# Attention scores of two heads in two 64-row tiles, and softmax probabilities normalised on GpSimd

## The chip, the cores and the metric

One Trainium2 chip, all eight NeuronCores, one image of the batch on each core; the cores exchange nothing. The time of a run is the device time of its slowest core in microseconds (us). The figure compared is the median of several runs. In what follows PE is TensorE (its weight loads are listed as PEld), ACT is ScalarE, DVE is VectorE, POOL is GpSimd and SP is SyncE.

## The reference

Four layers run one after the other over an image of 16 x 16 tokens with 192 channels: an attention block (L0), a bottleneck (L1), a Fourier mixer (L2) and a second attention block (L3). The change touches the two attention blocks alone. Each has 12 heads of 16 channels and windows of 14 x 14 tokens. The image is padded to 28 x 28, so that there are four windows: one full one, and three that hold only the last two rows, the last two columns, or the 2 x 2 corner.

```python
y = _ln(x, ln1_g, ln1_b)
y = jnp.pad(y, ((0, 0), (0, pad), (0, pad), (0, 0)))      # 16x16 -> 28x28, then four 14x14 windows
qkv = y.reshape(bw, tok, c) @ qkv_w + qkv_b
q, k, v = (qkv[0], qkv[1], qkv[2])                        # [window*head, 196, 16]
attn = jnp.einsum('bqd,bkd->bqk', q * scale, k)
rel_h = jnp.einsum('bhwc,hkc->bhwk', qr, Rh)
rel_w = jnp.einsum('bhwc,wkc->bhwk', qr, Rw)
attn = attn + bias.reshape(bw * NH, tok, tok)             # rel_h along rows of keys, rel_w along columns
attn = jax.nn.softmax(attn, axis=-1)
out = jnp.einsum('bqk,bkd->bqd', attn, v)                 # heads joined, then @ proj_w + proj_b
x = shortcut + out
y2 = jax.nn.gelu(_ln(x, ln2_g, ln2_b) @ mlp_w1 + mlp_b1, approximate=False) @ mlp_w2 + mlp_b2
return x + y2
```

## The kernel before

The program is written by hand for each engine; every engine runs its list in order and waits on semaphores. All data are fp32. Nothing is scheduled by a planner: the order of work is the order of the calls in the functions `front_*`, `attention_*` and `mlp_*`.

**Front of a block.** After the layer norm, PE computes six logical products for queries and the first half of the keys (`project_half`), then the products of queries with relative positions (`rel_product`), then the second half of the keys and the values (`x_win` times `w_qkv`). ACT and DVE save them with their biases. The relative terms are turned by PE (`turned`) so that for each head there are 28 rows of them.

**One matmul for a head's scores.** `q_img[124, head, token]` holds, for every head, 96 rows of queries of which all but the head's 16 are masked to zero, and under them the 28 rows of relative terms. `k_win[124, half, window, key]` holds 96 rows of keys and 28 rows of ones and zeros that pick the relative terms. So a head's scores are one contraction over 124 rows.

**Units.** The attention runs over 16 units. A full unit is one head: two tiles of 112 queries by 196 keys. There are 12 of these; three units hold the row and column borders of four heads each, and one the corners of all heads. `scores` uses the three PSUM banks `u % 3`. In step `s` of `attention_pe`, PE computes scores of unit `s` and transposes the probabilities of unit `s - 3`. In the same step DVE takes the maxima of unit `s` (L772), inverts the sums of unit `s - 2` (L765) and multiplies its probabilities by the inverses (L778, two instructions for a unit). ACT takes the exponentials with their sums (L853) and saves most transposed units (`save_pt`, L359); DVE saves three of them. Outputs of four heads (`outputs_full`, `outputs_border`) follow when their units are saved, then the projection (L595), and DVE adds the result to `x_res` (L795).

```python
S = [ps[:, b, 0:2 * KEYS].rearrange("p (t k) -> p t k", t=2) for b in (0, 1, 2)]
PT = [ps[0:HALF, u % 3 if u >= UNITS - 2 else 3 + u % 2, :] for u in range(UNITS)]
...
if u >= 3:
    pe.wait_ge(exp_done, u - 2)
```

**GpSimd.** In an attention block POOL copies the windows of `xnT` (L397), masks four heads' queries (L387), lays the value bias (L373) and gathers the border queries (L407 to L412). It has nothing else to do until the second layer norm. `keep_warm` issues products of an idle operand on PE where it would otherwise pause.

## Time and profile before

| | us |
|---|---|
| median of 3 runs (137.17 to 137.31) | 137.29 |
| the profiled execution, device time | 137.28 |
| its span on the slowest core | 135.5 |
| span of all cores | 134.1 to 135.5 |
| granted clock of TensorE, all cores | 0.999 to 1.000 |

The span runs from the first to the last instruction; 1.8 us of the device time lie around it. Times of the profile are us from the span's start. The profile has a page with busy shares, the chain that ended last and the costliest groups of instructions; and the trace behind it can be asked for a timeline of any window, for groups by form (shape), and for busy time by stretch. A "line" is a line of the kernel's source.

### The profile page before, as it was taken

Reading aid. Unit: us, or ns where it says so; the run is one execution under the profiler, and the core shown is the slowest. Engines: PE = TensorE matmul, PEld = TensorE weight load, DVE = VectorE, ACT = ScalarE, POOL = GpSimd, SP = SyncE. Lnnn points to the kernel's source line nnn. Section 1 sums busy time; section 2 is a strip of 40 time slices with the busy share of each in tenths; the row PEclk is TensorE's granted clock in tenths of the full one; section 3 lists DMA queues with packets and bytes.
Section 4 is the critical chain, followed back from the end, with each engine's and each line's share of the span. In section 5 each row is a group of like instructions: output and inputs, shape, how many; then the busy total and the mean of one; then the engine's idle time right before and its main releaser. Section 6 shows DMA issues by size and latency. Waiting matters only on the chain.

```text
span 135.5 us, 3426 instructions; the slowest of 8 cores (134.1 to 135.5 us)
## 1 busy us (share of the span) xinstructions
PE 128.3 (95%) x1344; PEld 105.8 (78%) x1344; DVE 73.1 (54%) x239; ACT 78.3 (58%) x235; POOL 23.4 (17%) x52
## 2 busy tenths in 40 slices
PE   6999999999999979998999999999989999998992
PEld 6987977576868869996778897888766767787991
DVE  6511867997877570044301471558898797473002
ACT  4557088599669337261526018639689696816420
POOL 8026400100000059307200003600010000003000
PEclk9999999999999999999999999999999999999999
DMA  4659940000007860398100000000000000000001
GB/s 93 144 91 105 219 126 9 5 0 0 5 0 139 209 189 15 63 192 230 37 0 5 0 0 0 5 0 5 0 7 0 0 5 0 5 0 0 5 0 58
DMA packets 5544, 6.66 MB, mean 49 GB/s; under 512 B 552, under 2 KB 4264, under 8 KB 5528
## 3 DMA queue, kind: packets, MB, share of 16 engines
q1 hardware_dynamic: 5384, 6.34, 21.9%
q8 instruction: 11, 0.18, 0.5%
q10 hardware_dynamic: 144, 0.10, 0.3%
q14 instruction: 5, 0.04, 0.1%
HBM read 6.24 MB, written 0.20 MB: 47 GB/s over the span
## 4 chain that ended last, share of the span: by engine, by line
PE 82%; DVE 14%; issue 1%; POOL 1%; POOLq 0%
PE ps L167 12%; PE ps L542 10%; PE ps L516 10%; PE ps L655 8%; PE ps L434 6%; PE ps L483 6%; PE ps L648 5%; PE ps L562 4%; PE ps L595 3%; DVE neg_max L772 2%; PE ps L527 2%; DVE probs L778 2%; DVE q_img L731 2%; DVE x_n L224 2%; PE ps L450 2%; PE ps L460 2%
## 5 line engine op out<-in xcount | busy, mean ns | idle before, releaser
L853 ACT ACTIVATE probs<-ps,neg_max 112x196 f32<-112x196 f32 (+1 forms) x62 | 26.2, 438 | 9.1 <-DVE neg_max L772 8.8
L167 PE MATMUL ps<-idle_operand 128*128 128x128 f32 x166 | 24.2, 301 | 1.1 <-DVE idle_operand L1157 1.1
L167 PEld LDWEIGHTS ps<-idle_operand 128*128 128x128 f32 x166 | 22.7, 215 | 1.7 <-DVE idle_operand L1157 1.1
L772 DVE TENSOR_REDUCE neg_max<-ps 112x2 f32<-112x392 f32 (+2 forms) x32 | 17.4, 549 | 5.1 <-PE ps L516 2.9
L516 PE MATMUL ps<-L_k_win,q_img 124*112 124x196 f32 x96 | 19.8, 335 | 0.4 <-issue 0.4
L542 PE MATMUL ps<-constants_and_vectors,probs 112*98 112x112 f32 (+1 forms) x124 | 18.1, 270 | 1.1 <-DVE probs L778 1.1
L542 PEld LDWEIGHTS ps<-constants_and_vectors,probs 112*98 112x98 f32 (+1 forms) x124 | 11.8, 127 | 7.3 <-DVE probs L778 4.7
L778 DVE TENSOR_SCALAR probs<-probs,inv 112x196 f32<-112x196 f32 (+1 forms) x62 | 17.0, 316 | 0.1
L516 PEld LDWEIGHTS ps<-L_k_win,q_img 124*112 124x112 f32 x96 | 14.8, 176 | 2.4 <-issue 2.4
L853 ACT ACTIVATION_READ_ACCUMULATOR probs<-ps,neg_max 112x1 f32 (+1 forms) x62 | 13.3, 215 | 0.0
L359 ACT COPY probsT<-ps 98x448 f32<-98x448 f32 (+1 forms) x24 | 13.2, 556 | 0.2
L177 ACT ACT_TABLE_LOAD x9 | 11.5, 1283 | 1.3 <-PEq L1226 1.2
L655 PE MATMUL ps<-xnT,L_w 96*128 96x256 f32 x48 | 11.8, 382 | 0.0
L806 DVE TENSOR_TENSOR x_res<-x_res,ps 128x192 f32<-128x192 f32 x4 | 1.4, 349 | 17.9 <-PE ps L648 17.9
L863 ACT ACTIVATE hT<-ps,constants_and_vectors 128x256 f32<-128x256 f32 x12 | 5.7, 472 | 7.4 <-PE ps L655 7.4
L420 POOL TENSOR_TENSOR x_res<-x_res,vectors_along_channels 128x192 f32<-128x192 f32 x4 | 2.4, 590 | 43.9 <-DVE x_n L224 43.9
L655 PEld LDWEIGHTS ps<-xnT,L_w 96*128 96x128 f32 x48 | 8.8, 190 | 1.2 <-ACT xnT L236 0.3
L205 ACT ACTIVATE L_ln_std<-L_ln_moments,epsilon 128x1 f32<-128x1 f32 x8 | 2.4, 295 | 11.8 <-DVE L_ln_moments L200 11.8
L648 PE MATMUL ps<-L_w,hT 128*128 128x192 f32 x48 | 9.1, 326 | 0.0
L648 PEld LDWEIGHTS ps<-L_w,hT 128*128 128x128 f32 x48 | 8.3, 190 | 0.4
L838 ACT COPY q_img<-ps 28x512 f32<-28x512 f32 x8 | 4.6, 576 | 6.8 <-PE ps L483 6.6
L236 ACT ACTIVATE xnT<-ps,constants_and_vectors 96x256 f32<-96x256 f32 x5 | 2.8, 561 | 9.1 <-PE ps L230 9.1
(108 smaller groups left out, 185.9 us busy)
## 6 DMA issues: line engine op xcount, KB each, us to landing
L_w<-in_L_conv_mlp_w SPq DMA_DIRECT2D x4, 576.0 KB, 8.6
L_w_qkv<-in_L_conv_qkv_w SPq DMA_DIRECT2D x2, 432.0 KB, 6.6
L_w_proj<-in_L_proj SPq DMA_DIRECT2D x2, 288.0 KB, 6.5
vectors_along_channels<-in_along SPq DMA_DIRECT2D x1, 384.0 KB, 5.0
L_k_win<-in_key_onehot SPq DMA_DIRECT2D x4, 85.8 KB
L_rel_pos<-in_L_rel_pos SPq DMA_DIRECT2D x12, 24.5 KB, 2.2
dft<-in_dft SPq DMA_DIRECT2D x1, 288.0 KB, 5.8
idft<-in_idft SPq DMA_DIRECT2D x1, 288.0 KB, 6.6
```

What stands on the lines that cost most here:

```text
L167: nc.tensor.matmul(ps[:, bank, 0:128], idle[:, :], idle[:, :], start=True, stop=True)
L177: nc.scalar.activation(unused[:, n:n + 1], epsilon[:, 0:1], function)
L359: copy(dst, PT[u][:, 0:cols]).then_inc(pt_saved[by_vector(u)], 1)
L434: mm = nc.tensor.matmul(ps[0:CH, bank, 0:TOK], w_qkv[:, k, at:at + CH], xnT[:, k, :], start=k == 0, stop=k == 1)
L483: mm = nc.tensor.matmul(dst, rel_tok[m][:, b, heads, :].rearrange("p e k -> p (e k)"), ident, start=m == 0 and b == 0, stop=m == 1 and b = ...
L516: mm = nc.tensor.matmul(S[bank][0:QHALF, t, :], q_img[:, n, QHALF * t:QHALF * t + QHALF], k_win[:, n // HH, 0, :], start=True, stop=True, ...
L542: mm = nc.tensor.transpose(PT[u][:, at:at + q], probs[0:q, u % RING, t, HALF * k:HALF * k + HALF], start[0:q, 0:q])
L648: return nc.tensor.matmul(ps[:, Y_BANKS[t], 0:C], hT[:, f, 128 * t:128 * t + 128], w2[:, f, :], start=f == 0, stop=f == FT - 1)
L655: mm = nc.tensor.matmul(ps[:, H_BANKS[f % 3], 0:TOK], w1[:, k, 128 * f:128 * f + 128], xnT[:, k, :], start=k == 0, stop=k == 1)
L772: nc.vector.tensor_reduce(neg_max[0:q, s % RING, 0:n], S[s % 3][0:q, 0:n, :], AXX, ALU.max, negate=True).then_inc(max_done, 1)
L778: nm = nc.vector.tensor_scalar(probs[0:q, p % RING, t, :], probs[0:q, p % RING, t, :], inv[0:q, p % RING, t:t + 1], None, ALU.mult)
L853: ex = nc.scalar.activation(probs[0:q, s % RING, t, :], S[s % 3][0:q, t, :], ACT.Exp, bias=neg_max[0:q, s % RING, t:t + 1], accum_out=sums ...
```

## The change

Queries and keys of a pair of heads are laid out in four blocks of 32 rows: `q_pair[128, parity, slot, token]` and `k_pair[128, slot, window, key]`. Rows 0 to 63 serve one pair of heads and rows 64 to 127 another. In each half, 32 rows hold keys of two heads (the query of one masked out by parity) and 32 rows hold relative terms and their ones. A head's scores are then a contraction over 64 rows, and `scores(pe, pair)` issues those of two heads, one in each half of the array, into two of four PSUM banks. There are eight pairs, 16 units; the corners have gone into the second border pair.

The probabilities are multiplied by the inverse sums on GpSimd (`normalise_pool`), two instructions for a unit; in units 12 to 15 the first of the two stays on DVE. The inverses stay on DVE. Both transposes of a pair step follow the scores of the next pair. The transposed units are saved by ACT (even) and DVE (odd). The biases of queries, keys and values are a row of ones in `xnT` and `x_win` against a row more in `w_qkv`; the padded keys and values are still laid by GpSimd. The keys are saved whole (`kT`), then placed by DVE (the full window) and GpSimd (the borders). The masked queries are all made by ACT (`masked_act`), and one DVE instruction for each (`queries_dve`) adds the turned relative terms. All four key products stand ahead of the relative products. `key_onehot` is loaded once, in six loads, instead of twice in each block.

```diff
-UNIT_ORDER = [(quad, n) for quad in range(QUADS - 1) for n in range(5)] + ["corner"] + [(QUADS - 1, n) for n in (4, 0, 1, 2, 3)]
+PAIRS = [("full", 0, 0), ("full", 1, 0), ("full", 0, 2), ("full", 1, 2), ("borders", None, None), ("full", 0, 1),
+         ("last_borders", None, None), ("full", 1, 1)]
+UNIT_ORDER = [pair for pair in PAIRS for _ in range(2)]
 UNITS = len(UNIT_ORDER)
-FULL_END = [UNIT_ORDER.index((quad, 3)) for quad in range(QUADS)]
...
+BORDER_UNITS = [(8, 9), (8, 9), (12, 13)]
+Q_ORDER = [(0, 0), (1, 0), (0, 1), (0, 2), (1, 2), (1, 1)]
+REL_COLUMN = [4 * (e % 2) + (1, 0, 3, 2)[e // 2] for e in range(8)]
+SAVED_BY_VECTOR = range(1, UNITS, 2)
+NORMALISED_BY_VECTOR = [(u, 0) for u in range(12, UNITS)]
 RING = 8
...
+        q_pair = sb("q_pair", [128, 2, 3, TOK])
+        q_cols = sb("q_cols", [128, 6, SIDE * EDGE])
+        q_corner = sb("q_corner", [128, 3, 2, EDGE * EDGE])
+        k_pair = sb("k_pair", [128, 3, WINDOWS, KEYS])
...
+                for banks, at, done in ((Q_BANKS, 0, q_product), (K_BANKS, 256, k_product)):
+                    for part in range(2):
+                        for k in range(2):
+                            mm = nc.tensor.matmul(ps[:, banks[part], 0:TOK],
+                                                  w_qkv[0:CH + 1 - k, k, at + 128 * part:at + 128 * part + 128],
+                                                  xnT[0:CH + 1 - k, k, :], start=k == 0, stop=k == 1)
+                        mm.then_inc(done, 1)
...
+            def scores(pe, pair):
+                kind, par, slot = PAIRS[pair]
+                if pair == 0:
+                    pe.wait_ge(k_placed, 4)
                     pe.wait_ge(kv_loaded, 16 * len(kv_loads))
+                if pair == 1:
+                    pe.wait_ge(v_saved, 4)
+                if kind == "full":
+                    pe.wait_ge(q_ready, Q_ORDER.index((par, slot)) + 1)
+                else:
+                    pe.wait_ge(k_border, 12)
+                    pe.wait_ge(cols_ready, 3)
+                if pair >= 2:
+                    pe.wait_ge(exp_done, 2 * pair - 2)
+                for t in range(2):
+                    for at in range(2):
+                        bank, rows = s_bank(2 * pair + at), rows_in(at)
+                        if kind == "full":
+                            mm = nc.tensor.matmul(S[bank][0:QHALF, t, :],
+                                                  q_pair[rows, par, slot, QHALF * t:QHALF * t + QHALF],
+                                                  k_pair[rows, slot, 0, :], start=True, stop=True, skip_group_check=True)
+                            continue
...
+                mm.then_inc(s_ready, 2)
...
+                for vec in (False, True):
+                    if normalised(u, vec):
+                        pe.wait_ge(p_ready[vec], normalised(u, vec))
...
+                scores(pe, 0)
+                turned(pe, 1)
+                for pair in range(1, len(PAIRS)):
+                    scores(pe, pair)
+                    for u in (2 * pair - 3, 2 * pair - 2):
+                        if u >= 0:
+                            transposes(pe, u)
+                    if pair == 3:
+                        outputs_full(pe, 0)
+                    if pair == 6:
+                        outputs_full(pe, 1)
+                    if pair == 7:
+                        for quad in range(2):
                             outputs_border(pe, quad).then_inc(pv_done, 1)
...
+                transposes(pe, UNITS - 3)
+                transposes(pe, UNITS - 2)
+                outputs_corner(pe).then_inc(corner_done, 1)
+                transposes(pe, UNITS - 1)
+                pe.wait_ge(o_saved, 1)
+                outputs_border(pe, 2)
+                pe.wait_ge(proj_loaded, 16 * len(proj_loads))
+                for quad in range(2):
+                    pe.wait_ge(o_saved, quad + 1)
+                    projection(pe, 0, [quad])
+                outputs_full(pe, 2).then_inc(pv_done, 1)
...
+                nc.vector.scalar_tensor_tensor(dst, ps[:, TURN_BANKS[par], TOK * (slot % 2):TOK * (slot % 2) + TOK],
+                                               constants("rel_masks")[:, slot // 2:slot // 2 + 1], dst,
+                                               ALU.mult, ALU.add).then_inc(q_ready, 1)
...
+                dve.wait_ge(k_saved, 2)
+                for q, slots in ((0, slice(0, 2)), (2, slice(0, 2)), (1, slice(2, 3)), (3, slice(2, 3))):
+                    place_keys_dve(dve, q, slots)
...
+            def normalise_pool(pool):
+                for u in range(UNITS):
+                    for t in range(2):
+                        if not by_vector_normalised(u, t):
+                            normalise(nc.gpsimd.tensor_scalar, pool, u, t)
+                    if u == 4:
+                        border_queries_pool(pool)
...
+                for pair in range(len(PAIRS)):
+                    for u in (2 * pair, 2 * pair + 1):
+                        maxima_dve(dve, u)
+                        if u:
+                            normalise_dve(dve, u - 1)
+                        if u + 1 < len(Q_ORDER):
+                            queries_dve(dve, u + 1)
+                        if u >= 3 and by_vector(u - 3):
+                            save_pt(nc.vector.tensor_copy, dve, u - 3)
+                normalise_dve(dve, UNITS - 1)
+                save_pt(nc.vector.tensor_copy, dve, UNITS - 3)
+                copy_corner_dve(dve)
+                dve.wait_ge(o_saved, QUADS - 1)
+                save_corner_dve(dve, slice(0, QUADS - 1))
+                save_pt(nc.vector.tensor_copy, dve, UNITS - 1)
+                save_last_dve(dve)
+                dve.wait_ge(last_saved, 1)
+                save_corner_dve(dve, slice(QUADS - 1, QUADS))
...
+                    exponentials_act(act, u)
+                    if u >= 2 and not by_vector(u - 2):
+                        save_pt(nc.scalar.copy, act, u - 2)
+                for quad in range(2):
+                    save_outputs_act(act, quad)
+                save_pt(nc.scalar.copy, act, UNITS - 2)
```

DVE at the start of a block's attention, before. `neg_max` are the negated maxima, `sums` the sums of the exponentials, `inv` their inverses, `ps` PSUM:

```order
L772 TENSOR_REDUCE neg_max<-ps 112x2 [waits L0_scores] x2
L765 RECIPROCAL inv<-sums 112x2 [waits L0_exp_done]
L772 TENSOR_REDUCE neg_max<-ps 112x2 [waits L0_scores]
L778 TENSOR_SCALAR probs<-probs,inv 112x196 [waits L0_inv_done]
L778 TENSOR_SCALAR probs<-probs,inv 112x196
L765 RECIPROCAL inv<-sums 112x2 [waits L0_exp_done]
L772 TENSOR_REDUCE neg_max<-ps 112x2 [waits L0_scores]
L778 TENSOR_SCALAR probs<-probs,inv 112x196 [waits L0_inv_done]
L778 TENSOR_SCALAR probs<-probs,inv 112x196
```

and now:

```order
L717 TENSOR_REDUCE neg_max<-ps 112x2 [waits L0_scores]
L680 SCALAR_TENSOR_TENSOR q_pair<-ps,constants_and_vectors,q_pair 128x256 [waits L0_q_masked,L0_rel_turned_1]
L717 TENSOR_REDUCE neg_max<-ps 112x2 [waits L0_scores]
L723 RECIPROCAL inv<-sums 112x2 [waits L0_exp_done]
L680 SCALAR_TENSOR_TENSOR q_pair<-ps,constants_and_vectors,q_pair 128x256 [waits L0_q_masked,L0_rel_turned_0]
L717 TENSOR_REDUCE neg_max<-ps 112x2 [waits L0_scores]
L723 RECIPROCAL inv<-sums 112x2 [waits L0_exp_done]
L680 SCALAR_TENSOR_TENSOR q_pair<-ps,constants_and_vectors,q_pair 128x256 [waits L0_q_masked,L0_rel_turned_0]
L717 TENSOR_REDUCE neg_max<-ps 112x2 [waits L0_scores]
```

A query instruction now stands between the first two maxima, and waits for the second turning of the relative terms; the products `probs<-probs,inv` are gone from this place.

PE at the end of a block's attention, before (`corner_T` and `probsT` are saved transposed probabilities, `oT` the saved outputs), from the last but one transposes on:

```order
L542 MATMUL ps<-constants_and_vectors,probs 98x112 [waits L0_probs_ready]
L542 MATMUL ps<-constants_and_vectors,probs 98x112 x3
L542 MATMUL ps<-constants_and_vectors,probs 98x112 [waits L0_probs_ready]
L542 MATMUL ps<-constants_and_vectors,probs 98x112 x3
L576 MATMUL ps<-probsT,L_v_win 32x14x2 [waits L0_pt_saved_dve,L0_pt_saved_act,L0_outputs_saved]
L576 MATMUL ps<-probsT,L_v_win 32x14x2 x7
L576 MATMUL ps<-probsT,L_v_win 32x32 x8
L595 MATMUL ps<-L_w_proj,oT 128x192
L562 MATMUL ps<-probsT,L_v_win 32x14x14 [waits L0_pt_saved_dve,L0_pt_saved_act]
L562 MATMUL ps<-probsT,L_v_win 32x14x14 x7
L595 MATMUL ps<-L_w_proj,oT 128x192 [waits L0_corner_outputs_saved]
L595 MATMUL ps<-L_w_proj,oT 128x192
```

and now:

```order
L544 MATMUL ps<-constants_and_vectors,probs 98x112 [waits L0_pt_saved_act,L0_probs_ready_dve,L0_probs_ready_pool]
L544 MATMUL ps<-constants_and_vectors,probs 98x112 x3
L587 MATMUL ps<-probsT,v_win 32x4 [waits L0_pt_saved_dve,L0_pt_saved_act]
L587 MATMUL ps<-probsT,v_win 32x4 x23
L544 MATMUL ps<-constants_and_vectors,probs 98x112 [waits L0_pt_saved_dve,L0_probs_ready_dve,L0_probs_ready_pool]
L544 MATMUL ps<-constants_and_vectors,probs 98x112 x3
L575 MATMUL ps<-probsT,v_win 32x14x2 [waits L0_pt_saved_dve,L0_pt_saved_act,L0_outputs_saved]
L575 MATMUL ps<-probsT,v_win 32x14x2 x7
L575 MATMUL ps<-probsT,v_win 32x32 x8
L595 MATMUL ps<-L_w_proj,oT 128x192 [waits L0_outputs_saved,L0_projection_loaded]
L595 MATMUL ps<-L_w_proj,oT 128x192 [waits L0_outputs_saved]
L560 MATMUL ps<-probsT,v_win 32x14x14 [waits L0_pt_saved_dve,L0_pt_saved_act]
```

The 24 corner products have moved from ahead of the last two units' transposes to between them, and wait for the saved unit 13; two projections stand ahead of the last full outputs.

GpSimd between the masking of the queries and the second layer norm, before:

```order
L387 TENSOR_TENSOR q_img<-qT,constants_and_vectors 96x256 x3
L373 COPY L_v_win<-vectors_along_channels 98x12x16 [waits first_vector_along_channels_loaded]
L373 COPY L_v_win<-vectors_along_channels 98x12x16 x3
L407 COPY q_cols<-q_img 124x128 [waits L0_rel_saved_act,L0_q_masked_dve]
L411 COPY q_cols<-q_img 124x256 [waits L0_q_masked_pool,L0_rel_saved_dve,L0_q_masked_dve,L0_q_masked_act]
L412 COPY q_corner<-q_img 124x48
```

and now (first layer; the ISA row is a change of the engine's code library, which stood ahead of L387 before):

```order
L406 COPY k_pair<-kT 32x4
L729 ISA
L729 TENSOR_SCALAR probs<-probs,inv 112x196 [waits L0_inv_done,L0_k_border_placed]
L729 TENSOR_SCALAR probs<-probs,inv 112x196 [waits L0_inv_done] x9
L414 COPY q_cols<-q_pair 128x192 [waits L0_q_with_rel]
L417 COPY q_corner<-q_pair 128x3x4 x2
L729 TENSOR_SCALAR probs<-probs,inv 112x196 [waits L0_inv_done] x6
```

Ten of a block's 28 products on GpSimd stand ahead of the border queries, and 18 behind them.

## Rows read from the trace of the kernel before

**Rows 1.** The page, busy time of each engine and the chain that ended last:

```profile
PE 128.3 (95%) x1344; PEld 105.8 (78%) x1344; DVE 73.1 (54%) x239; ACT 78.3 (58%) x235; POOL 23.4 (17%) x52
...
PE 82%; DVE 14%; issue 1%; POOL 1%; POOLq 0%
```

**Rows 2.** Busy by stretch (us; x instructions), attention of the second block:

```profile
92.00:114.50 22.50, 21.75 (x287) 16.28 (x286) 18.92 (x64) 17.95 (x73) 0.90 (x3) 1.00 0.01 3
```

**Rows 3.** Timeline (start, duration, engine, line, operation), front of the second block:

```profile
82.04 2.40 PEld L434 LDWEIGHTS ps<-xnT,L_w_qkv 96*96 96x96 f32 x12 [0.24 <-ACT xnT L236]
...
84.80 1.21 PEld L450 LDWEIGHTS ps<-L_rel_pos,qT 96*32 96x32 f32 x64 [0.36 <-issue]
...
86.66 1.72 DVE L712 TENSOR_SCALAR q_img<-qT,constants_and_vectors 96x256 f32<-96x256 f32 x6
...
89.12 0.97 PEld L483 LDWEIGHTS ps<-constants_and_vectors,rel_by_token_cols 128*128 128x128 f32 x8
```

**Rows 4.** Timeline, the second block's attention from its first scores to its sum:

```profile
91.04 2.21 PE L516 MATMUL ps<-L_k_win,q_img 124*112 124x196 f32 x12
...
113.38 0.57 DVE L772 TENSOR_REDUCE neg_max<-ps 112x2 f32<-112x392 f32 x1 [0.72 <-PE ps L516]
...
114.40 0.41 ACT L853 ACTIVATE probs<-ps,neg_max 112x196 f32<-112x196 f32 x1
...
114.70 0.20 ACT L853 ACTIVATION_READ_ACCUMULATOR probs<-ps,neg_max 112x1 f32 x1
...
115.52 0.97 PE L542 MATMUL ps<-constants_and_vectors,probs 112*98 112x112 f32 x8
...
116.53 0.62 DVE L359 COPY probsT<-ps 98x448 f32<-98x448 f32 x1 [0.79 <-PE ps L542]
...
117.34 0.87 PE L562 MATMUL ps<-probsT,L_v_win 98*32 98x196 f32 x16
...
119.42 0.35 DVE L795 TENSOR_TENSOR x_res<-x_res,ps 128x192 f32<-128x192 f32 x1 [0.45 <-PE ps L595]
```

**Rows 5.** Timeline, weight loads of scores and transposes, the same block:

```profile
97.26 0.37 PEld L542 LDWEIGHTS ps<-constants_and_vectors,probs 112*98 112x98 f32 x4 [0.31 <-issue]
...
101.89 0.62 PEld L516 LDWEIGHTS ps<-L_k_win,q_img 124*112 124x112 f32 x4
...
103.36 0.16 PEld L527 LDWEIGHTS ps<-L_k_win,q_cols 124*32 124x32 f32 x8 [0.15 <-issue]
...
103.55 0.30 PEld L527 LDWEIGHTS ps<-L_k_win,q_img 124*32 124x32 f32 x8
```

**Rows 6.** Groups by form of DVE and ACT (xcount, busy us, mean ns):

```profile
L772 DVE TENSOR_REDUCE neg_max<-ps 112x2 f32<-112x392 f32 x24 | 13.3, 560 | 3.0 <-PE ps L516 2.9
...
L937 DVE SCALAR_TENSOR_TENSOR L_hid<-ps,constants_and_vectors,L_hid 12x256 f32<-12x256 f32 x1 | 0.5, 472 | 1.9 <-ACT L_hid L928 1.9
...
L853 ACT ACTIVATE probs<-ps,neg_max 112x196 f32<-112x196 f32 x48 | 20.2, 436 | 4.7 <-DVE neg_max L772 4.4
...
L359 ACT COPY probsT<-ps 98x448 f32<-98x448 f32 x20 | 10.8, 547 | 0.2
```

**Rows 7.** Groups by form of POOL:

```profile
L373 POOL COPY L_v_win<-vectors_along_channels 98x192 f32<-98x192 f32 x8 | 2.6, 370 | 1.1 <-DMA vectors_along_channels<-in_along 1.1
...
L904 POOL TENSOR_TENSOR x_res<-x_res,vectors_along_channels 128x192 f32<-128x192 f32 x2 | 1.2, 621 | 0.5 <-DVE x_n L224 0.5
L978 POOL TENSOR_SCALAR L_weights<-L_weights 96x384 f32<-96x384 f32 x1 | 1.2, 1173 | 0.0
...
L397 POOL COPY x_win<-xnT 96x56 f32<-96x56 f32 x4 | 0.8, 228 | 0.0
```

**Rows 8.** The source line 387 on POOL, its change of code library:

```profile
L387 POOLq MODIFY_POOL_CONFIG  x2: 8/8/8, 9.9 to 9.9; - x2
```

**Rows 9.** Timeline, POOL in the first block:

```profile
11.44 2.33 POOL L387 TENSOR_TENSOR q_img<-qT,constants_and_vectors 96x256 f32<-96x256 f32 x4 [1.50 <-ACT qT L821]
...
14.88 1.43 POOL L373 COPY L_v_win<-vectors_along_channels 98x192 f32<-98x192 f32 x4 [1.11 <-DMA vectors_along_channels<-in_along]
```

More of the change, by code:

```diff
@@ L22 @@
 QUADS = HEADS // 4
-HALVES, HH = 2, HEADS // 2
 KEYS = WS * WS
@@ L827, in front_act @@
-                ev.then_inc(k_saved[0], 1)
+                for part in range(2):
+                    act.wait_ge(q_product, part + 1)
+                    nc.scalar.copy(qT[:, :, part, :], ps[:, Q_BANKS[part], 0:TOK].rearrange("c (y z) -> c y z", z=SIDE)
+                                   ).then_inc(q_saved, 1)
+                act.wait_ge(q_saved, 2)
+                masked_act(act, 0)
+                for part in range(2):
+                    act.wait_ge(k_product, part + 1)
+                    nc.scalar.copy(kT[:, part, :], ps[:, K_BANKS[part], 0:TOK]).then_inc(k_saved, 1)
@@ new lines, in exponentials_act @@
+            def exponentials_act(act, u):
+                rows = QHALF if UNIT_ORDER[u][0] == "full" else 128
+                act.wait_ge(max_done, u + 1)
+                if u >= RING:
+                    act.wait_ge(t_done, u + 1 - RING)
+                for t in range(2):
+                    ex = nc.scalar.activation(probs[0:rows, u % RING, t, :], S[s_bank(u)][0:rows, t, :], ACT.Exp,
+                                              bias=neg_max[0:rows, u % RING, t:t + 1],
+                                              accum_out=sums[0:rows, u % RING, t:t + 1])
+                ex.then_inc(exp_done, 1)
```

648 lines of the change are left out of this document (277 added, 371 removed).

## The prediction, made before the changed kernel had run

> **What bounds the kernel now.** The page says PE: 95% busy, and 82% of the chain that ended last [rows 1]. The stretches say the same of the attention, 21.75 of 22.50 us, but there DVE (18.92) and ACT (17.95) are close behind [rows 2]. So a cut on PE alone is worth little before another engine is late. The price of the attention is therefore read as a chain of moments, from the first scores to the sum into `x_res`: 91.04 to 119.42, 28.38 us [rows 4]. The first block shows the same rows 73.15 earlier, so what is found for a block counts twice. Within it, the last exponential ends at 114.90, 23.86 after the first scores, and its sum follows 4.5 later.
>
> **Part 1, PE.** A unit's scores are four passes, 0.62 us of weight loads; a unit's transposes are 0.37 [rows 5]. Two heads in two halves of the array should take 0.65 together: the eight passes of four 32-column tiles start within 0.19 (103.36 to 103.55) and not in eight times 0.155 [rows 5], so tiles do run side by side, if by columns. That saves 0.65 for each of 6 full pairs, 3.9 a block. But the tiling changes more often. Today it changes only at 32-column work: 0.15 of idle going in, 0.31 coming out [rows 5]; full scores and transposes follow each other without. Now each pair of scores is tiled and the transposes behind it are not: 0.46 for each of 8 pairs, 3.7, less 1.8 for the four tiled score units of now. PE's net gain is about 2.0 a block, and it counts only where PE is what is late.
>
> Ahead of the tiling cost stands only the row. The Trainium skill ("TensorEngine Tiling (Array Packing)", Key Properties) says that a change of tiling mode drains the array, and the trace's idle agrees; the sum goes by the rows.
>
> **Part 2, the front.** All key products now stand ahead of the relative ones: four passes more, at 2.40 / 12, 0.8; the relative products run over 112 columns instead of 84, 1.21 x 112 / 84, 0.4 more [rows 3]. The second half of the keys leaves the place behind them, four passes, minus 0.8, and the values stay. On DVE the placing of keys (1,176 columns at 1.72 us for 6 x 256, 1.3 us [rows 3]) ends at about the relative products' end, hidden by the value products. At the end four copies on ACT of 0.58 become one DVE instruction of 0.47 (the same instruction on 12 x 256 took 0.472 [rows 6]), but the first scores need only one either way. Sum: plus 0.4; less 0.36, the idle ahead of the relative products [rows 3], which the key passes now fill; plus 0.1 for a change of tiling ahead of the first scores: **+0.15** (0 to +0.6, if that idle stays). The border keys on GpSimd are 12 copies at 0.19 to 0.23 [rows 7], 2.6 us, hidden behind the front. In the first block they stand behind the value bias, whose load landed at 14.88 [rows 9]; it is now issued behind 0.6 MB of key constants, so an estimated 3 us later. Then GpSimd is free at about 22, when its first product is due at 22.3; cover gone, it costs what is over.
>
> **Part 3, the start of the attention.** Take the first scores as 0. They end at 0.85; PE turns relative terms (16 passes, twice 0.97 [rows 3]) until 3.05. DVE's query instruction waits for that and stands ahead of the second maxima: query 3.1, maxima 3.6 to 4.1 (0.48 between starts, 0.56 long [rows 6]), exponentials until 5.0. The first inverse is at 4.0, so GpSimd starts at **4.3**. Now units 1 and 2 have their scores at once and only DVE is behind.
>
> **Part 4, the products on GpSimd.** DVE took 0.24 between starts for one product. The trace has no such product on GpSimd. From below: a copy of 192 columns, 0.37, and 1.43 for four [rows 7, 9]. From above: the one TENSOR_SCALAR, 1.173 for 384 columns [rows 7]; half of it with a fixed 0.15 (a copy of 56 columns takes 0.228) is 0.67. A two-operand product of 192 columns takes 0.62, two in 1.21 [rows 7]. I take **0.60**, by the two arithmetic rows. Then a unit costs 1.2, and GpSimd is the bound: ACT needs 0.82 for a unit and 0.41 for every other save, 1.03 [rows 6]. Units 0 to 10 are 11 x 1.2 = 13.2; the border queries (three copies, 0.85) and one wait of 0.3 for unit 4 stand between them. The last scores (pair 7) wait for the transposes of unit 10 and the second full outputs: 0.4 + 0.15 + 0.65 + 0.15 = 1.4. So they start at 4.3 + 13.2 + 1.15 + 1.4 = **20.0** (before, the last scores were at 21.4).
> With 0.37 GpSimd is no longer late; the loop over two pairs (scores, maxima, exponentials, inverse, product, transposes) and DVE's queries and saves bound it, and the same steps give 18.7.
>
> On this price the Trainium skill ("GPSIMD Engine Reference", Engine selection) says that one-input work is roughly at line rate there. The copies agree and the TENSOR_SCALAR row does not. By the rule the last scores would come at 18.7 and the time at 138.1.
>
> **Part 5, the end.** From 20.0: both units of the pair are ready at 20.9. DVE does maxima, inverse, product and a save (0.48 + 0.1 + 0.24 + 0.55) before the second maxima, ready at 22.9; the exponentials end at 23.8, as now. Inverse and product of unit 15 until 24.3, and only then DVE saves unit 13 (0.62, 24.9). The 24 corner products wait for that save and stand ahead of unit 15's transposes: 24.95 to 25.9, transposes 26.0 to 26.6. Save 0.65, but two projections (0.64 and two changes of tiling) hold PE until 27.9. From the full outputs to the sum it was 117.34 to 119.42, 2.1. So the sum is at **30.0**, against 28.4: +1.6. Now the save of unit 15 starts 25.5 after the first scores, then 26.6.
>
> **The sum.** 137.28 + 2 x (1.6 + 0.15) = **140.8 us**, made against the profiled execution (137.28), which is the median (137.29) within 0.01. The price of one product sets the ends: at 0.37 a block takes 28.65 + 0.15, 138.1; at 0.67 it is 11 x 0.14 = 1.5 later, 143.9.
>
> **Rivals.**
> GpSimd at the rate of its copies (0.53 or less): 138.1, range 137.0 to 139.4. For: the copies. Against: the only TENSOR_SCALAR.
> Faster: GpSimd at copy rate and changes of tiling that cost nothing on the path, as between full scores and transposes now. That takes 7 x 0.15 from the loop and about 0.9 from the end, twice: 138.1 - 3.9 = 134.2. Against: the idle of 0.15 and 0.31 at every 32-column piece. It wins from about 0.2 a pair.
> The halves of the array do not run side by side: every pair's scores take 0.65 more, of which some 3 us a block are not hidden in waits for GpSimd: 146.8. Against: the 32-column rows. No row shows halves by rows.
> A change of code library ahead of GpSimd's first product, in the first block, with nothing in front to hide it: where GpSimd is due at 22.3. In the trace the same change stood at 9.9 and the product behind it started 1.50 after the copies' end, released by ACT [rows 8, 9], so it took 1.5 at most and costs up to 1.2 here.
> The Trainium skill ("GPSIMD Engine Reference", Instruction dispatch) gives about 6 us for a first call after a load; that would end at about 27 and give 145.5, and the row of 1.50 speaks against it.
>
> **How the numbers follow.** GpSimd bound at 0.53 to 0.67: 0.50, its own range 139.4 to 143.9. Copy rate: 0.18, of which 0.03 within 0.2% and 0.02 faster, since the front may cost nothing. Faster rival: 0.20. Serial halves: 0.08. Late code: 0.04. About 0.03 of the first lies within 0.2%, as the steps of the hand-made chain are each good to a tenth. That gives faster 0.22, same 0.06, slower 0.72, with 0.2% as about what a measurement of this kernel can tell from no change. The range leaves out the late and serial cases (0.12) and the lower part of the faster rival (0.07): 133.8 to 143.9.
>
> **What would show it.** TENSOR_SCALAR on POOL at 0.6 with POOL nearly without idle from the first product to unit 11; PE waiting for POOL ahead of the transposes; the second maxima of each block 4 us after the first scores; save of unit 15 behind the corner products. Right on the halves: 0.65 of weight loads for the eight passes of a pair. Wrong: POOL products near 0.35, or ACT without waits between exponentials.

## The result, and the profile after

The changed kernel takes **151.39 us** (median of 4, 150.21 to 151.63), the kernel before 137.23 (4 runs, 137.16 to 137.31): a ratio of 1.1015 (95% interval 1.0957 to 1.1072). The forecast was 140.8, its range ended at 143.9. Slower was right. The distance is four times the forecast: 14.2 us and not 3.5. Medians here are of all executions, and ratios leave out those in which the chip was in a slower state.

The page of the changed kernel, the lines that answer to [rows 1] and two more (the granted clock in 40 slices; the products on GpSimd):

```profile
PE 128.6 (86%) x1356; PEld 103.7 (69%) x1356; DVE 67.5 (45%) x186; ACT 77.3 (52%) x233; POOL 71.8 (48%) x130
...
PEclk9999997899999699999999999999999999569999
...
PE 61%; POOL 21%; DVE 11%; issue 3%; ACT 2%; POOLq 0%; ACTq 0%
...
L729 POOL TENSOR_SCALAR probs<-probs,inv 112x196 f32<-112x196 f32 (+1 forms) x56 | 43.0, 783 | 12.1 <-DVE inv L723 12.1
```

PE fell from 95% to 86% of the span, though the span is longer, and a fifth of the chain is now one line of GpSimd. A product takes 0.78 us. The PEclk line has three dips; in the kernel before every slice is a 9.

GpSimd's timeline in the second block (start, duration, engine, line, operation):

```profile
102.34 7.52 POOL L729 TENSOR_SCALAR probs<-probs,inv 112x196 f32<-112x196 f32 x10 [6.71 <-DVE inv L723]
...
110.40 11.25 POOL L729 TENSOR_SCALAR probs<-probs,inv 112x196 f32<-112x196 f32 x15
```

Ten products in 7.52 us, fifteen in 11.25: 0.75 from start to start, 1.5 for a unit, with no gap from the first product to the border queries and from these to unit 12. That is an engine that sets the pace. What it does to the others is seen in the stretch of [rows 2], and behind it in the block's end (columns: stretch, length, busy PE, PEld, DVE, ACT, POOL, granted clock, DMA share, GB/s):

```profile
92.00:114.50 22.50, 17.86 (x233) 13.52 (x233) 12.09 (x33) 14.44 (x52) 14.57 (x31) 1.00 0.01 2
```

```profile
124.00:126.00 2.00, 0.66 (x5) 0.40 (x5) 1.26 (x4) 1.75 (x7) 1.71 (x2) 1.00 0.00 0
126.00:128.00 2.00, 2.00 (x84) 1.68 (x84) 0.74 (x3) 1.51 (x3) 0.00 (x0) 0.66 0.04 8
128.00:130.00 2.00, 2.00 (x22) 1.37 (x16) 0.22 (x1) 0.00 (x0) 0.00 (x0) 0.50 0.00 0
130.00:132.00 2.00, 2.00 (x19) 1.26 (x12) 0.59 (x2) 0.00 (x0) 0.00 (x0) 0.50 0.00 0
132.00:134.00 2.00, 2.00 (x11) 2.00 (x9) 0.51 (x2) 0.00 (x0) 0.00 (x0) 0.63 0.00 0
```

In the attention PE, DVE and ACT all have idle time. At the end PE works 0.66 of 2 us, and then, when all that is left is PE's own work, its granted clock is 0.50 to 0.66: the lower of its two levels, 1.2 GHz, for most of 8 us. TensorE's timeline there:

```profile
124.86 0.59 PE L544 MATMUL ps<-constants_and_vectors,probs 112*98 112x112 f32 x4 [0.79 <-POOL probs L729]
126.00 0.66 PE L587 MATMUL ps<-probsT,v_win 98*32 98x4 f32 x48 [0.55 <-DVE probsT L362]
126.59 0.97 PE L544 MATMUL ps<-constants_and_vectors,probs 112*98 112x112 f32 x4
...
128.08 1.65 PE L595 MATMUL ps<-L_w_proj,oT 128*128 128x192 f32 x4
129.66 1.54 PE L560 MATMUL ps<-probsT,v_win 98*32 98x196 f32 x16
```

The same transposes take 0.59 at 124.86 and 0.97 at 126.59, the full outputs 1.54 where they took 0.87 [rows 4]. Two waits, 0.79 for GpSimd and 0.55 for a save on DVE, stand ahead of the fall.

The account, in the profiled executions (151.35 against 137.28, so 14.1), on the slowest core of each: from the first scores to the sum it is 98.20 to 133.45, 35.25 us, in the second block and 34.60 in the first, against 28.38 [rows 4]: 13.1. The fronts add 0.55 in the first block and, in the second, 9.34 from PE's first product to the first scores against 8.97: 0.37.

Not every core of this execution lost so much. Core 2 had the same two waits at its second block's end, and its clock stayed up (first its span beside that of the slowest core, then TensorE's timeline on core 2):

```profile
core 2: 144.8 us, clock 0.976
...
core 7: 149.6 us, clock 0.954
```

```profile
123.15 0.59 PE L544 MATMUL ps<-constants_and_vectors,probs 112*98 112x112 f32 x4 [0.79 <-POOL probs L729]
124.28 0.66 PE L587 MATMUL ps<-probsT,v_win 98*32 98x4 f32 x48 [0.55 <-DVE probsT L362]
124.87 0.59 PE L544 MATMUL ps<-constants_and_vectors,probs 112*98 112x112 f32 x4
```

### The profile page after: what moved, and what is told of

Read it like the earlier page. It is cut to its first block, busy times and chain, and to the rows that moved or that the text cites. A ratio compares the mean times of both kernels' runs of the same rounds, so it can differ in the third digit from the quotient of the medians.

```text
span 149.6 us, 3469 instructions; the slowest of 8 cores (144.8 to 149.6 us)
## 1 busy us (share of the span) xinstructions
PE 128.6 (86%) x1356; PEld 103.7 (69%) x1356; DVE 67.5 (45%) x186; ACT 77.3 (52%) x233; POOL 71.8 (48%) x130
## 4 chain that ended last, share of the span: by engine, by line
PE 61%; POOL 21%; DVE 11%; issue 3%; ACT 2%; POOLq 0%; ACTq 0%
POOL probs L729 20%; PE ps L185 10%; PE ps L648 7%; PE ps L485 5%; PE ps L439 5%; PE ps L641 5%; PE ps L595 4%; PE ps L510 3%; PE ps L560 3%; PE ps L544 2%; PE ps L452 2%; DVE neg_max L717 2%; PE ps L461 2%; DVE x_n L242 2%; PE ps L248 2%
## 5 line engine op out<-in xcount | busy, mean ns | idle before, releaser
L729 POOL TENSOR_SCALAR probs<-probs,inv 112x196 f32<-112x196 f32 (+1 forms) x56 | 43.0, 783 | 12.1 <-DVE inv L723 12.1
L544 PE MATMUL ps<-constants_and_vectors,probs 112*98 112x112 f32 (+1 forms) x128 | 20.0, 286 | 12.5 <-POOL probs L729 11.9
L544 PEld LDWEIGHTS ps<-constants_and_vectors,probs 112*98 112x98 f32 (+1 forms) x128 | 12.9, 134 | 19.9 <-POOL probs L729 19.4
L717 DVE TENSOR_REDUCE neg_max<-ps 112x2 f32<-112x392 f32 (+1 forms) x32 | 17.9, 561 | 15.7 <-PE ps L510 9.1
L510 PE MATMUL ps<-k_pair,q_pair 64*112 64x196 f32 x96 | 11.8, 366 | 1.3 <-DVE q_pair L680 1.3
L362 ACT COPY probsT<-ps 98x448 f32<-98x448 f32 (+1 forms) x16 | 8.7, 545 | 6.4 <-PE ps L544 6.4
L510 PEld LDWEIGHTS ps<-k_pair,q_pair 64*112 64x112 f32 x96 | 7.8, 182 | 4.0 <-issue 4.0
L362 DVE COPY probsT<-ps 98x448 f32<-98x448 f32 (+1 forms) x16 | 10.1, 632 | 0.7 <-PE ps L544 0.7
L392 POOL COPY x_win<-xnT 96x56 f32<-96x56 f32 (+2 forms) x8 | 2.0, 281 | 15.4 <-DVE xnT L259 15.4
L680 DVE SCALAR_TENSOR_TENSOR q_pair<-ps,constants_and_vectors,q_pair 128x256 f32<-128x256 f32 x12 | 5.7, 475 | 7.9 <-PE ps L485 7.9
```

The costliest lines, as they stand in the source:

```text
L362: copy(probsT[:, u, 0:cols], PT[u][:, 0:cols]).then_inc(pt_saved[by_vector(u)], 1)
L510: mm = nc.tensor.matmul(S[bank][0:QHALF, t, :], q_pair[rows, par, slot, QHALF * t:QHALF * t + QHALF], k_pair[rows, slot, 0, :], start=True ...
L544: mm = nc.tensor.transpose(PT[u][:, at:at + q], probs[0:q, u % RING, t, HALF * k:HALF * k + HALF], start[0:q, 0:q])
L717: nc.vector.tensor_reduce(neg_max[0:rows, u % RING, :], S[s_bank(u)][0:rows, :, :], AXX, ALU.max, negate=True).then_inc(max_done, 1)
L729: op(probs[0:rows, u % RING, t, :], probs[0:rows, u % RING, t, :], inv[0:rows, u % RING, t:t + 1], None, ALU.mult).then_inc(p_ready[by_vec ...
```

## The experiments

Two questions: is it the price of a product on GpSimd (theory A), or the pairs, their tilings and their order (rival B)? And what does the fall of the clock at a block's end cost (theory A counts it as a loss of its own; rival C: nothing, or it has another cause than TensorE's waits)? "Pace" below is the time from the start of a block's first maxima to the start of its last, and "end" the time from there to the start of the sum. In the changed kernel the pace is 24.4 and 24.0 and the end 9.2 and 10.3 in the two blocks; in the kernel before they are 21.15 and 6.04 in both. The second block's maxima, first and last:

```profile
99.17 0.57 DVE L717 TENSOR_REDUCE neg_max<-ps 112x2 f32<-112x392 f32 x1 [1.15 <-PE ps L510]
...
123.19 0.56 DVE L717 TENSOR_REDUCE neg_max<-ps 112x2 f32<-112x392 f32 x1
```

**Another form of the product.** GpSimd multiplies by the inverse spread over the row:

```diff
-normalise(nc.gpsimd.tensor_scalar, pool, u, t)
+nc.gpsimd.tensor_tensor(probs[0:rows, u % RING, t, :], probs[0:rows, u % RING, t, :],
+                        inv[0:rows, u % RING, t:t + 1].to_broadcast([rows, KEYS]), ALU.mult)
```

> The products stay on GpSimd, but as a two-operand product with the inverse spread over the row, not as a product with a per-row scalar. Theory A (the price of one product on GpSimd, 0.75 us from start to start where 0.60 was assumed, sets the pace, and a fall of TensorE's clock at the blocks' ends comes on top): a two-operand product of 192 columns took 0.62, so 0.60 to 0.62 here, 11 units x 0.28 = 3.1 a block, 151.4 - 6.2 = 145.2 us (143.5 to 147). Rival B (the pairs themselves, their changes of tiling and the order around them cost the time, GpSimd only looks busy): 150 or more, with GpSimd now idle between units.

Measured **145.11** (144.73 to 145.45; ratio 1.0551, interval 1.0523 to 1.0580). Groups by form of GpSimd in this run:

```profile
L745 POOL TENSOR_TENSOR probs<-probs,inv 112x196 f32<-112x196 f32 x44 | 21.6, 511 | 16.6 <-DVE inv L723 15.7
```

Same work, 0.51 instead of 0.78, and GpSimd waits again. The pace is 20.8 in both blocks on every core. Rival B expected 150 or more; it falls as the main cause.

**Both products in one instruction, and products of half the width.** In `tt1` one GpSimd instruction takes both tiles of a unit (392 columns); in `narrow` GpSimd multiplies 98 of the 196 columns and leaves the others unnormalised:

```diff
+nc.gpsimd.tensor_tensor(probs[0:rows, u % RING, :, :], probs[0:rows, u % RING, :, :],
+    inv[0:rows, u % RING, :].rearrange("p (t o) -> p t o", o=1).to_broadcast([rows, 2, KEYS]), ALU.mult)
```

```diff
+n = KEYS if by_vector_normalised(u, t) else HALF
-op(probs[0:rows, u % RING, t, :], probs[0:rows, u % RING, t, :], inv[0:rows, u % RING, t:t + 1], None,
+op(probs[0:rows, u % RING, t, 0:n], probs[0:rows, u % RING, t, 0:n], inv[0:rows, u % RING, t:t + 1], None,
```

> As in the run with two-operand products (145.1 us, 0.51 us each), but both products of a unit as one instruction of 392 columns on GpSimd. It separates a fixed cost for each instruction from a cost for each column: with a fixed share of 0.1 to 0.2 us the one instruction takes 0.82 to 0.92 and not 1.02. In the run with 0.51 us GpSimd was no longer without idle time, so that the time should hardly move: 144.8 us (143.8 to 145.5). If GpSimd's price were still the bound there, 11 x 0.15 a block would be gone, 141.8.

> GpSimd multiplies only the first 98 of the 196 columns of each tile (the others stay unnormalised). It tells how the price is made up, and what the chain gives at about the price of 0.60 that the prediction took. From two rows (384 columns 1.17 us, 196 columns 0.78) a product of 98 columns takes 0.58; if the price were by columns alone, 0.39. Theory A: 0.58, GpSimd's idle time returns, the last maxima come some 21.3 us behind the first (24.4 and 24.0 in the changed kernel, 20.8 with products of 0.51), 146.5 us (144.5 to 148). With 0.39: not under the 145.1 of the run with 0.51 by much, since GpSimd was not the bound there.

Measured 145.65 (145.17 to 145.97), just above its range of 143.8 to 145.5, and 144.72 (143.73 to 145.10). Groups by form, first of `tt1`, then of `narrow`:

```profile
L744 POOL TENSOR_TENSOR probs<-probs,inv 112x392 f32<-112x392 f32 x20 | 16.7, 838 | 15.6 <-DVE inv L723 15.6
```

```profile
L730 POOL TENSOR_SCALAR probs<-probs,inv 112x98 f32<-112x98 f32 x44 | 23.6, 547 | 14.3 <-DVE inv L723 13.8
L730 POOL TENSOR_SCALAR probs<-probs,inv 128x98 f32<-128x98 f32 x12 | 6.9, 580 | 2.9 <-DVE inv L723 2.7
```

The two-operand form costs (0.838 - 0.511) / 196 = 1.7 ns a column and 0.18 an instruction. The form with a scalar costs, from 0.55 to 0.58 at 98 columns, 0.77 at 196 and 1.17 at 384 [rows 7], about 2.1 ns a column and **0.36 an instruction**. With products of 0.55 the pace is 20.5, and with one of 0.84 for two it is 20.7. From 0.77 to 0.55 the pace fell by 3.6 us, and 22 products bound throughout would have given 4.8: the price stops mattering at about 0.6, an estimate from these two runs. In `narrow` a block's last maxima came 0.8 us earlier than expected: the price had stopped mattering sooner than I had it.

**The products on GpSimd alone, in the kernel before.** Its products of units 0 to 11 go to GpSimd. With GpSimd's list in order, that also fixes where the gather of border queries stands: between the products of unit 1 and unit 2:

```diff
+for p in units:
+    pool.wait_ge(inv_done, p + 1)
+    for t in range(n):
+        nm = nc.gpsimd.tensor_scalar(probs[0:q, p % RING, t, :], probs[0:q, p % RING, t, :],
+                                     inv[0:q, p % RING, t:t + 1], None, ALU.mult)
+    nm.then_inc(p_ready[1], 1)
```

> The kernel before, with one part of the change alone: the products of units 0 to 11 (23 a block) are on GpSimd in the same form as in the changed kernel, and nothing else is changed. Theory A (the price): 0.78 each, 1.56 a unit where a unit of the kernel before takes 1.36, so 12 x 0.2 a block and about 1 at the start, 3.4 a block: 144 us (142.5 to 146), and up to 5 more if TensorE's idle time makes its clock fall here too. Rival B (the pairs, tilings and orders of the change cost the time): within 1.5 us of the kernel before.

Measured **144.77** (144.41 to 145.91; ratio 1.0553, interval 1.0509 to 1.0597), 7.4 us over the kernel before. Its group on GpSimd:

```profile
L422 POOL TENSOR_SCALAR probs<-probs,inv 112x196 f32<-112x196 f32 x32 | 24.1, 773 | 2.0 <-DVE inv L778 1.9
```

The total is in theory A's range, but not all of it is the price. The gather waits for queries that DVE masks, and GpSimd stands behind it; then PE stands for GpSimd (first block, GpSimd and then TensorE):

```profile
26.24 0.40 POOL L413 COPY q_cols<-q_img 124x256 f32<-124x256 f32 x1 [2.48 <-DVE q_img L744]
```

```profile
28.35 0.59 PE L555 MATMUL ps<-constants_and_vectors,probs 112*98 112x112 f32 x4 [2.43 <-POOL probs L422]
```

The pace on this core is 24.6 and 24.8, some 3.6 us a block above the kernel before, and this wait stands in both blocks. By price alone, 12 units at 1.5 (19 products in 14.4 us behind the gather) instead of 1.36 give an estimate of 1.7 a block, so that the place of the gather accounts for much of the rest. The hit on 144 is therefore partly luck, and the run doesn't give the price alone. It shows that moving the products, with the list order that this brought, costs 7.4 us without any pairs. The price itself rests on the runs with other forms and widths.

**Idle matmuls in TensorE's waits.** Twice, in `warm` many, in `few` as many as the waits seemed to hold:

```diff
+keep_warm(FILLERS.get(u, 2), (4, 6)[u % 2])      # warm: {0: 12, 12: 4, 13: 4, 14: 6, 15: 2}
 for vec in (False, True):
     if normalised(u, vec):
         pe.wait_ge(p_ready[vec], normalised(u, vec))
...
+keep_warm(FILLERS.get(u, 0), (4, 6)[u % 2])      # few: {0: 5, 14: 3}, and 2 ahead of the corner products
```

> Idle matmuls (128x128, about 0.13 us each) stand where TensorE waits for products: 12 ahead of the first transposes, 2 ahead of each of the others, 4 to 6 at the block's end. Theory A: the granted clock stays at its upper level at both blocks' ends (it stood at 0.53 to 0.61 at 48 to 52 us and at 0.50 to 0.66 at 126 to 134), the 4 + 8 us there shrink to their work at full clock, 12 x 0.43 = 5.1 us: 146.3 us (145 to 148.5), and GpSimd's pace is the same. Rival C (the low clock is not due to TensorE's idle time, or its cost is covered by waits): within 1 us of 151.4.

> The changed kernel with only as many idle matmuls (0.23 us each) as its waits held: 5 ahead of the first transposes (they waited 1.24 us), 3 ahead of unit 14's (0.79), 2 ahead of the corner products (0.55). Theory A: GpSimd's pace is the same (last maxima 24.4 and 24.0 us behind the first), the clock stays up at the blocks' ends, and from the last maxima to the sum it takes about 7.3 us in both blocks, where it took 9.2 and 10.3: 151.4 - 1.9 - 3.0 = 146.5 us (145.5 to 149, if one end falls all the same). Rival C (the low clock at a block's end isn't due to TensorE's idle time just before, or it costs nothing): 150.5 to 151.5.

`warm` measured 160.29 (159.55 to 162.02), worse than doing nothing. I had read the count of records in the trace as matmuls; each idle matmul leaves two, and takes 0.23 to 0.25 us, not 0.13. The clock held in the attention, but TensorE became the bound: 27% of the chain are idle matmuls. It decides nothing between theory A and rival C.

`few` used the right size. Its median is 150.12, outside the 145.5 to 149 expected, and its executions lie apart, 146.88 to 152.46. Span and mean granted clock of cores in the profiled one:

```profile
core 0: 144.6 us, clock 1.000
...
core 2: 150.7 us, clock 0.976
```

In the fastest execution all eight cores had 0.999 or more, and that is the 146.88. On core 0 the end of the second block takes 7.23 us instead of 10.26:

```profile
124.00:126.00 2.00, 1.92 (x87) 1.72 (x87) 0.97 (x3) 1.61 (x3) 0.00 (x0) 1.00 0.03 8
126.00:128.00 2.00, 2.00 (x25) 1.39 (x24) 0.59 (x2) 0.00 (x0) 0.00 (x0) 1.00 0.00 0
```

Its pace is the changed kernel's (24.1), and the ends are 7.2 to 7.4 in both blocks on all eight cores. So the clock costs 151.4 - 146.9 = **4.5 us**, from the one execution in which it held everywhere. The changed kernel agrees without an idle matmul: its core 2, with an end of 7.24 in both blocks, is 4.8 us ahead of core 7 in the same execution. Rival C falls. The run is not a repair, since on four cores time was lost between the two attentions instead. On core 2 (idle time ahead of the row in brackets):

```profile
56.86 0.53 PE L248 MATMUL ps<-constants_and_vectors,x_n 128*96 128x128 f32 x3 [3.19 <-issue]
```

TensorE stood for 3.19 us with nothing in the profile to wait for, behind a stretch in which the DMA share was 1.02, and from 58 to 64 its granted clock was 0.50 to 0.53. What it stood for isn't shown by the trace.

**One or both products of a unit on DVE.**

```diff
-NORMALISED_BY_VECTOR = [(u, 0) for u in range(12, UNITS)]
+NORMALISED_BY_VECTOR = [(u, 0) for u in range(UNITS)]                         # half
+NORMALISED_BY_VECTOR = [(u, t) for u in range(UNITS) for t in range(2)]       # vec
```

> The first product of every unit is on DVE (0.24 to 0.32), the second on GpSimd (0.75). Theory A: GpSimd has 0.75 a unit and is no longer late; ScalarE's exponentials and saves and DVE's chain set the pace at about 1.25 a unit or less, 3 us a block or more are gone: 143 us (140 to 147), less if the clock also holds. Rival B: 149 or more.

> All products are on DVE, GpSimd has none: what is left of the change is the pairs of tiles, the queries and the biases. Theory A: DVE has 0.48 + 0.1 + 2 x 0.24 and half a save of 0.55, and queries of 0.35 at first, some 1.35 a unit, so 143 us (141 to 147) and as little idle on DVE as GpSimd had. Rival B: as late as the changed kernel, 150 or more, with no engine near its limit.

`half`: 148.56 (145.27 to 148.72), outside the 140 to 147 expected, and no sure ratio, since its executions lie apart too. Within one execution its cores tell the price of the clock with nothing else changed:

```profile
core 0: 139.7 us, clock 1.000
...
core 3: 146.7 us, clock 0.930
```

At full clock it is near what theory A gave (pace 22.0, against 24.4 and 24.0), and the clock alone takes up to 7.0 us. In the fastest execution the cores also lie apart with it, from 138.6 at 1.000 to 143.4 at 0.964.

`vec`: **156.28** (155.12 to 158.46; ratio 1.1320, interval 1.1289 to 1.1350). Theory A missed by 13 us. Rival B's "150 or more" came true, but not its reason, that no engine would be near its limit. Two stretches of its first block:

```profile
28.00:32.00 4.00, 1.69 (x16) 1.20 (x20) 3.89 (x13) 2.75 (x11) 0.60 (x3) 0.85 0.00 2
32.00:36.00 4.00, 4.00 (x55) 2.25 (x44) 1.82 (x7) 1.55 (x8) 0.00 (x0) 0.50 0.01 4
```

DVE is the bound (3.89 of 4), TensorE is busy for 1.69, and in the next 4 us it has the lower clock and is the bound itself, while DVE idles. A product on DVE took 0.32, and with maxima, inverses, queries and saves on DVE a unit needs 1.5 and more (maxima of units 1, 2, 3 and 4 at 21.80, 23.33, 24.85, 26.38) where I had 1.35. To take GpSimd out does not repair the change: DVE's load, with the queries and saves that the change gave it, has a share in this, and so has the clock. How much each has isn't separated.

**The order on DVE, at the start and at the end.** `start` puts the second maxima and the first inverse ahead of the second query, `tail` the save of unit 13 ahead of unit 15's inverse and product:

```diff
-for pair in range(len(PAIRS)):
+maxima_dve(dve, 0)
+maxima_dve(dve, 1)
+normalise_dve(dve, 0)
+queries_dve(dve, 1)
+queries_dve(dve, 2)
+for pair in range(1, len(PAIRS)):
```

```diff
-normalise_dve(dve, UNITS - 1)
 save_pt(nc.vector.tensor_copy, dve, UNITS - 3)
+normalise_dve(dve, UNITS - 1)
```

> DVE takes the second maxima and the first inverse ahead of the second query, not behind it. The first inverse moves from 3.8 us behind the first scores to about 2.5, and GpSimd starts 1.3 us earlier in each block. Theory A (GpSimd without idle from its first product on is the bound): all that follows comes up to 1.3 us earlier, 151.4 - 2 x 1.2 = 149.0 us (148 to 150). Rival B (the pairs and the order around them are the bound): 151 or more, GpSimd waits in the middle for what it gained.

> DVE saves unit 13 ahead of unit 15's inverse and product, in the 0.56 us in which it waited for the last exponentials. The corner products no longer wait (0.55 us at 125.45 us). Theory A: 0.5 a block, 150.4 us, and more (up to 2 a block) if the shorter wait leaves the clock up at the end: 150.4 (146.5 to 150.8). Rival: the product of unit 15, now later, takes back what the save gives: 151.4.

`start`: 149.24 (ratio 1.0850, interval 1.0808 to 1.0892), about as expected, but not for the reason given alone. GpSimd begins 1.3 earlier and then waits once for 0.88, as rival B had it. On the slowest core the pace is 23.7 and 23.8 instead of 24.4 and 24.0, 1.0 us in all. Another 1.0 is the end, 8.8 and 9.7 instead of 9.2 and 10.3: where the clock fell, which this edit did not set out to move.

`tail`: **147.98** (147.18 to 148.67; ratio 1.0781, interval 1.0738 to 1.0824). The wait itself is 0.55 a block, 1.1 of the 3.4 us gained. The rest is the clock: three of the eight cores held 1.000 in the profiled execution, without one idle matmul. TensorE on core 0:

```profile
121.92 0.59 PE L544 MATMUL ps<-constants_and_vectors,probs 112*98 112x112 f32 x4 [0.79 <-POOL probs L729]
122.44 0.68 PE L587 MATMUL ps<-probsT,v_win 98*32 98x4 f32 x48
123.05 0.59 PE L544 MATMUL ps<-constants_and_vectors,probs 112*98 112x112 f32 x4
```

The 0.79 is still there, the 0.55 is gone, and the transposes behind the corner products take 0.59, not 0.97. Counted by what it gave, a wait of half a microsecond cost three times its length here.

**All that helped, together.** `combo` is the two-operand product with both orders; `combof` adds four idle matmuls a block (2 ahead of unit 14's transposes, 1 ahead of the corner products, 1 ahead of unit 15's; the expectation's "three" should read four).

> The changed kernel with three edits at once: two-operand products on GpSimd, second maxima and first inverse ahead of the second query, save of unit 13 ahead of unit 15's product. A block of its own edits: 20.8 - 0.6 us from the first to the last maxima, 6.7 from there to the sum, 26.9 where the kernel before has 27.2 and the changed one 33.6. With the front's +0.5 a block it is level with the kernel before where the clock holds: 138.0 us, and up to 4 more where it falls: 139 (137 to 142).

> As the run before, with three idle matmuls a block at the end (2 ahead of unit 14's transposes, 1 ahead of the corner products, 1 ahead of unit 15's), 0.23 us each. If what is left of the distance is the fall of the clock at the blocks' ends, this gives 138 us (137.3 to 140) and a granted clock of 1.0 there; if the fillers only take TensorE's time, 0.5 to 1 us more than the run before.

`combo` measured 141.41 (ratio 1.0304, interval 1.0285 to 1.0323) where 139 was expected (137 to 142): its pace is 20.8 and not 20.2. `combof` measured **139.28** (ratio 1.0134, interval 1.0117 to 1.0151). The clock's line on the page of `combof`; on that of `combo` three slices at the second block's end read 6, 5 and 8:

```profile
PEclk9999999999999999999999999999999999999999
```

With the clock held and GpSimd cheap, the change is still 1.9 us slower than the kernel before. In `combof` a block takes 27.8 from its first maxima to the sum, against 27.2 before (92.23 to 119.42): 0.6 a block, and the front. The start's edit gave nothing here: the pace is 20.8 with it and without. What binds then is, by the rows, the loop over two pairs: scores, maxima, exponentials, inverse, product, transposes. That is argued from a stretch like this one on core 2, and no run takes the pairs out or has them alone:

```profile
100.00:104.00 4.00, 3.21 (x63) 1.99 (x60) 2.19 (x8) 3.09 (x13) 3.42 (x9) 1.00 0.01 4
104.00:108.00 4.00, 3.28 (x52) 2.28 (x49) 3.40 (x10) 3.49 (x15) 2.95 (x6) 1.00 0.01 2
```

No engine is busy throughout, and TensorE, which the pairs relieved, is idle for a fifth of the time. No version here beats the kernel before.

## Why the prediction was wrong

**The step that failed is the price in Part 4: "I take 0.60, by the two arithmetic rows."** It measured 0.75 from start to start, also above the upper end of 0.67. That end was built from half of the one TENSOR_SCALAR of 1.173 [rows 7] "with a fixed 0.15", and the fixed 0.15 came from a copy; the operation's own is 0.36. The other arithmetic row, of 0.62, was a TENSOR_TENSOR, another form with another price (0.51 here with the inverse spread over the row). In the prediction's own chain the true price is 11 x 0.30 = 3.3 more a block, 6.6 in all: 147.4. The time with the clock held is 146.9. That the two come so near is partly luck: the last scores came 0.7 earlier in a block than this chain has them (22.58, where 20.0 plus 3.3 is 23.3), and the fronts cost 0.6 more in all.

`narrow` tests the chain from the other side. At its price of 0.55 the chain gives last scores at 18.9 (20.0 less 11 x 0.10) and 138.6 us (140.8 less 2 x 1.1). They came at 19.07, and the one core that held its clock (0.999, in one execution) had a span of 136.9, about 138.7 with the 1.8 us around it; as it is a single core, the test is a rough one. The rest of the run's 144.72 goes with the clock of the slowest cores (0.940 to 0.964).

**The step that was missing is TensorE's clock.** Part 1 said that PE's work counts only where PE is late, and nothing looked at what the new idle time does to the work behind it. That is 4.5 us, most of it where PE alone was left: the end of each block, 9.2 and 10.3 us from the last maxima to the sum, where `few` has 7.3 and 7.2 and the prediction's steps 7.6. The kernel before has no stretch at the lower clock, and the range had no room for one.

Point by point. That the time is slower by over 0.2%, with 0.72: right. Part 1: the eight passes of a pair take 0.60 (0.65 forecast). The change of tiling costs 0.15 going in, as forecast; coming out, 0.31 was forecast, and it mostly can't be seen, as PE then waits for GpSimd (where it doesn't, 0.25 at 121.63).

```profile
103.92 0.37 PEld L544 LDWEIGHTS ps<-constants_and_vectors,probs 112*98 112x98 f32 x4 [1.55 <-POOL probs L729]
104.45 0.60 PEld L510 LDWEIGHTS ps<-k_pair,q_pair 64*112 64x112 f32 x8 [0.15 <-issue]
```

So the rival of serial halves did not come. Part 2: +0.55 and +0.37 where +0.15 was taken and up to 0.6 allowed. Part 3: GpSimd's first product 4.14 behind the first scores, 4.3 forecast. The late code library: none, in the first block the first product came at 22.59, 0.33 behind the start of the first inverse. Part 4, beyond the price: the order of what is late was right: PE waits for GpSimd, which has no idle time from its first product to unit 12 in the second block, and one gap of 0.38 in the first. Part 5: the order at the end was right, with the corner products behind the save of unit 13 and ahead of unit 15's transposes. The rival of copy rate (138.1) and the faster one (134.2) fall with the price. No run has a price of 0.37. With 0.55, 0.51 and 0.42 (half of 0.84) the last scores came at 19.1, 19.0 and 18.9, near the 18.7 given to 0.37; and `combof`, with 0.51, two better orders and the clock held, is at 139.28, so 138.1 itself is not shown.

On this price the Trainium skill ("GPSIMD Engine Reference", Engine selection) was weighed, which calls one-input work roughly line rate there. The measurement decides: the form with one tensor operand took 0.77, the one with two 0.51.

## What to carry to other kernels

Take the price of a moved operation from rows of that very operation, at two sizes if there are, since its fixed part is its own; where there is one row, let the range hold the largest fixed part that row allows. Try the other form of the same product before you leave an engine: it was worth 6.3 us here. When you put work into an engine's list, look at what the entries between wait for: one gather cost GpSimd 2.48 us a block in `bpool`. And when a change makes TensorE wait, look at what it does next: where only its own work is left, a wait of half a microsecond can cost 1.7 (`tail`, 3.4 us for two), so close such waits (an order on another engine) before you fill them.

## What was not expected of the hardware

A fall of the granted clock at gaps this short. On the changed kernel's slowest core it fell in three places, each behind idle time of TensorE: 0.92 of 2 us busy ahead of the first (at 24 us), 1.13 and 1.16 ahead of the second (at 48), 0.66 ahead of the third (at 126). But a stretch with 1.09 of 2 us busy, at 106, had no fall, and core 2 had none at either block's end. In `bpool` the wait of 2.43 stands in both blocks of one core: behind the first the clock stayed at 1.00, behind the second it was 0.50 at 106 to 108. So each fall looked at stands behind idle time, but the same idle time does not always bring one; what decides isn't shown. The Trainium skill ("TensorE: Matmul & The Clock Gate", What's actually happening) has the low level as the default that activity releases; the two levels in the rows, and the run with fillers in which they stay at the upper one, agree.

Products of DVE and GpSimd that meet hold each other up. DVE timeline of the changed kernel:

```profile
119.92 1.10 DVE L729 TENSOR_SCALAR probs<-probs,inv 128x196 f32<-128x196 f32 x1
...
122.42 0.32 DVE L729 TENSOR_SCALAR probs<-probs,inv 128x196 f32<-128x196 f32 x1
```

DVE needs 0.32 alone (0.32 for all 64 in `vec`). While GpSimd was busy with products it took 1.10; in `half`, where DVE's mostly started 0.06 ahead, DVE kept its 0.32 and GpSimd's went from 0.77 to 0.90. In `tt` all eight of DVE's took 0.67 and GpSimd's kept its 0.51. Copies and maxima of DVE, which read the other memory, kept their 0.62 and 0.56. The Trainium skill ("SBUF — State Buffer", SBUF: two separate sides) describes a pair of ports shared by the two engines that the one which starts first holds for its whole instruction. The rows of `half` fit it, and 1.10 is about what a wait for one whole product gives (0.77 and 0.32). Those of `tt` do not fit as they stand: there DVE's product started first by 0.04 us (114.21 and 114.25) and was still the one held up.
